# Softmax quotient by a log difference and one exponential, with low parts made a step later

## The diff under test

ScalarE's exponential of minus the log and GpSimd's second multiplication go. Instead VectorE reads the score again from PSUM, scales it and subtracts the log of the running sum (written over `sums`); ScalarE takes one exponential of that difference with the attention bias, which is the quotient, into `w`; GpSimd multiplies the keys by it. The score bank is now free only after that subtraction (`diff_done`). GpSimd makes the low parts of xd and z in the step after the one in which they were made before, ScalarE casts the high part of xd at the start of the following step, and the orders of the four engines' lists are changed: TensorE turns both halves back right after the first score, before the second score and the keys. The first steps (k = -1, 0, 1) are reordered to suit; the lists of steps 0 and 1 of VectorE and ScalarE are left out below, except for the last lines of step 1, which stand interleaved with the old list of the loop (added lines ahead of `+ if k > 1:` and `+ if 1 < k < B:` belong to step 1).

```diff
--- before.py
+++ after.py
@@ -229,9 +229,9 @@
         w_done = sem("w_done")
         sum_done = sem("sum_done")
         lns_done = sem("lns_done")
-        inv_done = sem("inv_done")
+        diff_done = sem("diff_done")
+        share_done = sem("share_done")
         keys_done = sem("keys_done")
-        kw_done = sem("kw_done")
         pin_done = sem("pin_done")
         pooled_done = sem("pooled_done")
         attn_done = sem("attn_done")
@@ -472,7 +472,7 @@
                         wait(pe, z_done, k + 2)
                         wait(pe, zlo_first, 2 * (k + 1))
                     elif k == 0:
-                        wait(pe, w_done, 2)
+                        wait(pe, diff_done, 2)
                     turn_tiles(T if f == 0 else G[2], [z[:, (k + 1) % 2, j, f * P:(f + 1) * P] for j in range(J)], zt_done)
 
                 def turn_back(pair):
@@ -496,7 +496,7 @@
                             if k == 0:
                                 pe.wait_ge(s_wlo[ATT], 1)
 
-                        wait(pe, w_done, 2 * (n - 1) + 1 + h)
+                        wait(pe, diff_done, 2 * (n - 1) + 1 + h)
                         product(G[2 * h], ATT, h, z_turned[:, k % Z_RING], att_done)
 
                 def key(h):
@@ -551,10 +551,10 @@
                     turn_weights(VAL, G[3])
                     score(1)
                     turn_z(0)
-                    turn_z(1)
                     key(0)
                     pe.wait_ge(s_wlo[KEY], 1)
                     turn_weights(FFN, F[1])
+                    turn_z(1)
                     key(1)
                 if k == 1:
 
@@ -568,15 +568,11 @@
                     feed(1)
                 if 2 <= k < B:
                     score(0)
+                    turn_back(0)
+                    turn_back(1)
+                    score(1)
                     key(0)
-                    score(1)
-                    if k == 2:
-                        key(1)
-                        turn_back(0)
-                    else:
-                        turn_back(0)
-                        key(1)
-                    turn_back(1)
+                    key(1)
                     value(0)
                     value(1)
                     feed(0)
@@ -621,16 +617,16 @@
                             wait(act, *z_landed(n, k))
                         copy(z_parts[:, k % 2, 0], z[:, k % 2], zhi_done)
 
-                def z_high_off():
+                def z_high_made():
 
                     wait(act, z_done, 3)
                     copy(z_parts[:, 0, 0], z[:, 0], zhi_done)
 
-                def d_high(off=1):
-                    if runs(n, off):
-                        m, i = n + off, (k + off) % 2
-                        wait(act, xd_done, m + 1)
-                        wait(act, d_in[i], 16 * (m // 2))
+                def d_high():
+                    if runs(n, 0):
+                        i = k % 2
+                        wait(act, xd_done, n + 1)
+                        wait(act, d_in[i], 16 * (n // 2))
                         copy(d_parts[:, i, 0], xd[:, i], dhi_done)
 
                 def weight(h):
@@ -638,7 +634,7 @@
                         if k == 0 and h == 0:
                             act.wait_ge(s_coef, 1)
                         wait(act, att_done, 2 * n + 1 + h)
-                        wait(act, kw_done, n - 1)
+                        wait(act, pin_done, n - 1)
                         act.activation(w[:, k % 2, h], G[2 * h][:], ACT.Exp, bias=att_bias[:, h:h + 1],
                                        scale=att_scale[:, h:h + 1]).then_inc(w_done, 1)
 
@@ -654,10 +650,10 @@
                         wait(act, sum_done, 2 * n + 1 + h)
                         act.activation(sums[:, k % 2, h], sums[:, k % 2, h], ACT.Ln).then_inc(lns_done, 1)
 
-                def inv_sum(h):
+                def share(h):
                     if runs(n, 0):
-                        wait(act, lns_done, 2 * n + 1 + h)
-                        act.activation(sums[:, k % 2, h], sums[:, k % 2, h], ACT.Exp, scale=-1.0).then_inc(inv_done, 1)
+                        wait(act, diff_done, 2 * n + 1 + h)
+                        act.activation(w[:, k % 2, h], sums[:, k % 2, h], ACT.Exp, bias=att_bias[:, h:h + 1]).then_inc(share_done, 1)
 
                 def normalise(j):
                     if runs(n, 2):
@@ -713,51 +709,50 @@
...
-                if k > 1:
-                    weight(0)
-                    normalise(0)
-                    normalise(1)
-                    take_keys(0)
-                    d_high()
-                    weight(1)
-                    log_sum(0)
-                    inv_sum(0)
-                    take_keys(1)
-                    log_sum(1)
-                    inv_sum(1)
+                    share(0)
+                    share(1)
                     normalise(2)
                     normalise(3)
                     z_high()
                     guess()
+                if k > 1:
+                    d_high()
+                    weight(0)
+                    normalise(0)
+                    normalise(1)
+                    log_sum(0)
+                    weight(1)
+                    guess()
+                    take_keys(0)
+                    share(0)
+                    normalise(2)
+                    log_sum(1)
+                    take_keys(1)
+                    share(1)
+                    normalise(3)
+                    z_high()
 
             steps(act, step)
 
@@ -841,15 +836,9 @@
 
                 def weigh_keys():
                     if runs(n, 0):
-                        wait(pool, w_done, 2 * n + 2)
                         wait(pool, keys_done, 2 * n + 2)
-                        pool.tensor_tensor(keys[:, i], keys[:, i], w[:, i], ALU.mult).then_inc(kw_done, 1)
-
-                def divide():
-                    if runs(n, 0):
-                        wait(pool, kw_done, n + 1)
-                        wait(pool, inv_done, 2 * n + 2)
-                        pool.tensor_tensor(keys[:, i], keys[:, i], sums[:, i], ALU.mult).then_inc(pin_done, 1)
+                        wait(pool, share_done, 2 * n + 2)
+                        pool.tensor_tensor(keys[:, i], keys[:, i], w[:, i], ALU.mult).then_inc(pin_done, 1)
 
                 def normalise():
 
@@ -863,27 +852,16 @@
                     quantise(0)
                     dequantise(0)
                     split_bias()
+                    d_low(0)
+                    quantise(1)
                     weigh_keys()
-                    divide()
-                    quantise(1)
+                    dequantise(1)
+                if k > 0:
+                    z_low(1)
                     d_low(0)
-                if k == 1:
-                    z_low(1)
-                    dequantise(0)
-                    weigh_keys()
-                    divide()
-                    quantise(1)
-                    d_low(0)
-                    dequantise(1)
-                    z_low()
-                    d_low(1)
-                if k > 1:
                     quantise()
                     dequantise()
-                    d_low()
                     weigh_keys()
-                    divide()
-                    z_low()
 
             steps(pool, step)
 
@@ -1060,8 +1038,14 @@
                         if h == 0 and k > 1 and runs(n, AHEAD):
                             wait(dve, bn_done, J * (n + AHEAD + 1))
                         wait(dve, w_done, 2 * n + 1 + h)
-                        wait(dve, pin_done, n - 1)
+                        wait(dve, share_done, 2 * (n - 2) + 1 + h)
                         dve.tensor_tensor_scan(sums[:, k % 2, h], w[:, k % 2, h], zeros, 0.0, ALU.add, ALU.add).then_inc(sum_done, 1)
+
+                def subtract_log(h):
+                    if runs(n, 0):
+                        wait(dve, lns_done, 2 * n + 1 + h)
+                        dve.scalar_tensor_tensor(sums[:, k % 2, h], G[2 * h][:], att_scale[:, h:h + 1], sums[:, k % 2, h],
+                                                 ALU.mult, ALU.subtract).then_inc(diff_done, 1)
 
                 def pool_keys(h):
                     if runs(n, 0):
@@ -1157,80 +1141,84 @@
...
-                if 1 < k < B:
-                    refine(4, 1)
-                    tile_stats()
-                    sum_weights(0)
-                    tile_mean_var()
-                    finish(0)
-                    sum_weights(1)
-                    finish(1)
-                    attend(0)
-                    attend(1)
-                    block_max()
                     block_scale(0)
                     radicand(0)
                     block_scale(1)
                     radicand(1)
                     block_scale(2)
                     halve()
+                    pool_keys(0)
                     refine(0)
+                    pool_keys(1)
+                    for s in range(1, 5):
+                        refine(s)
+                if 1 < k < B:
+                    tile_stats()
```

(85 more changed lines are left out.)

## The computation

```python
xn = _layernorm(x, axis=-1)
x = x + _L0_attn_ref(xn, ...) + _L0_ffn_ref(xn, ...)

# _L0_attn_ref: a second layer norm, then
keys = jnp.einsum('bsd,ed->bse', h, Wk) + bk
values = jnp.einsum('bsd,ed->bse', h, Wv) + bv
key_att = jnp.einsum('bsd,ed->bse', keys, Wka) + bka
keys_weight = jnp.exp(key_att / jnp.sqrt(jnp.asarray(d_model, h.dtype)))
keys_weight = keys_weight / jnp.cumsum(keys_weight, axis=1)
pooled_keys = jnp.cumsum(keys_weight * keys, axis=1)
return pooled_keys * values

# _L0_ffn_ref: xn in blocks of 32 rounded to an fp6 grid (xd), the weight too (wd)
out = xd @ wd.T + bias
```

## The kernel as it stood

| | |
|---|---|
| median of 3 runs | 514.21 us (513.66 to 514.64) |
| profiled execution | 512.9 us, span 511.1 us |
| TensorE matmul busy | 416.1 us (81%), 2293 instructions |
| VectorE busy | 369.3 us (72%), 771 instructions |
| ScalarE busy | 299.1 us (59%), 479 instructions |
| GpSimd busy | 417.7 us (82%), 215 instructions |
| mean granted TensorE clock | 0.957 |
| HBM read, written | 18.22 MB, 16.78 MB; 68 GB/s over the span |

### Profiler output for the unedited kernel

One profiled execution on the slowest core, in us unless ns is written; L12 is line 12 of the kernel. 1 busy time (PEld: TensorE's weight loads), 2 busy tenths in 40 slices (PEclk: granted clock), 3 DMA queues, 4 the chain that ended last, 5 costly groups with the idle time before them and its releaser, 6 DMA issues. The chain is left out here.

```text
span 511.1 us, 7626 instructions
## 1 busy us (share of the span) xinstructions
PE 416.1 (81%) x2293; PEld 236.9 (46%) x2293; DVE 369.3 (72%) x771; ACT 299.1 (59%) x479; POOL 417.7 (82%) x215
## 2 busy tenths in 40 slices
PE   4883759988977989879879889797879889777995
PEld 2541425544544545445444445454445445444463
DVE  3889757687767787877777687767777876565664
ACT  3375265557765565676755566775655577765540
POOL 4488788898888888988888889888888988888851
PEclk9996969998999999989999999899999989999999
DMA  5805196555666555556665555566645344557442
GB/s 166 276 1 110 37 238 145 124 133 134 153 164 164 130 133 133 132 134 159 164 164 123 129 135 133 136 164 164 160 86 124 94 96 100 125 123 124 83 124 82
DMA packets 165395, 67.75 MB, mean 133 GB/s; under 512 B 131200, under 2 KB 165376, under 8 KB 165376
## 3 DMA queue, kind: packets, MB, share of 16 engines
q1 hardware_dynamic: 165376, 67.52, 55.3%
HBM read 18.22 MB, written 16.78 MB: 68 GB/s over the span
## 5 line engine op out<-in xcount | busy, mean ns | idle before, releaser
L445 PE MATMUL product<-z_turned,w_hi 128*128 128x512 f16 x320 | 126.1, 394 | 17.5 <-ACT keys L649 16.0
L446 PE MATMUL product<-z_turned,w_hi 128*128 128x512 f16 x320 | 125.6, 393 | 0.0
L1064 DVE TENSOR_TENSOR_SCAN sums<-w,zero_bank 128x512 f32<-128x512 f32 x64 | 77.9, 1217 | 65.3 <-ACT w L642 60.9
L447 PE MATMUL product<-z_turned,w_lo 128*128 128x512 f16 x320 | 124.8, 390 | 0.0
L598 ACT ACTIVATE d_parts<-xd 128x1024 f16<-128x1024 f32 x32 | 33.8, 1056 | 132.1 <-POOL xd L828 132.1
L834 POOL TENSOR_TENSOR d_parts<-xd,d_parts 128x1024 f16<-128x1024 f32 x32 | 68.1, 2129 | 36.3 <-ACT d_parts L598 36.3
L1069 DVE TENSOR_TENSOR_SCAN pooled<-keys,zero_bank 128x512 f32<-128x512 f32 x64 | 75.2, 1209 | 28.9 <-POOL keys L852 28.5
L846 POOL TENSOR_TENSOR keys<-keys,w 128x1024 f32<-128x1024 f32 x32 | 75.7, 2364 | 18.7 <-ACT keys L649 18.7
L852 POOL TENSOR_TENSOR keys<-keys,sums 128x1024 f32<-128x1024 f32 x32 | 75.4, 2357 | 2.5
L457 PE MATMUL result_bank<-bias_rows,ones 128*128 128x512 bf16 x64 | 25.2, 393 | 62.6 <-DVE xs L1084 62.6
L465 PE MATMUL result_bank<-w_lo,d_turned 128*128 128x256 f16 x256 | 74.0, 289 | 0.0
(11 more groups left out here) (108 smaller groups left out, 647.8 us busy)
## 6 DMA issues: line engine op xcount, KB each, us to landing
xs<-in_L_attn_hidden_states SPq DMA_DIRECT2D x32, 512.0 KB, 4.3
result<-xs SPq DMA_DIRECT2D x31, 512.0 KB, 3.0
d_turned<-d_parts SPq DMA_TRANSPOSE x32, 4.8
result<-xs SPq DMA_DIRECT2D x2, 256.0 KB, 2.2
z_turned<-z_parts SPq DMA_TRANSPOSE x30, 4.4
wka_nat<-in_L_attn_Wka SPq DMA_DIRECT2D x1, 256.0 KB, 2.7
w_nat<-in_L_attn_Wk SPq DMA_DIRECT2D x1, 256.0 KB, 3.0
w_nat<-in_L_ffn_weight SPq DMA_DIRECT2D x1, 256.0 KB, 5.0
```

The costliest lines, as they stand in the source:

```text
L445: pe.matmul(bank[:], w_hi[m][:, f, rows], turned[:, 0, :, f], start=(f == 0), stop=False)
L446: pe.matmul(bank[:], w_hi[m][:, f, rows], turned[:, 1, :, f], start=False, stop=False)
L447: last = pe.matmul(bank[:], w_lo[m][:, f, rows], turned[:, 0, :, f], start=False, stop=(f == H - 1))
L1064: dve.tensor_tensor_scan(sums[:, k % 2, h], w[:, k % 2, h], zeros, 0.0, ALU.add, ALU.add).then_inc(sum_done, 1)
```

## Forecast, written ahead of the run

GpSimd was taken to pace the 14.68 us step; afterwards VectorE's 12.6 us plus 0.3 us of waits gives 12.9. Over about 30 steps, 1.78 x 30 = 53 us, so 514.2 - 53 = 461 us, between 449 and 480.

## Timing with the edit

Faster: a run takes 7.8% less time than it did.

The changed kernel takes 473.86 us (473.21 to 475.44); the ratio to before is 0.922 (0.920 to 0.925), so it is faster by 7.8%. Its profiled span is 472.6 us, at a mean granted clock of 0.955 (0.957 before).

A forecast was written before the change was run, and what follows sets the result against it.

The forecast's parts named there:

- GpSimd paces the step.: Steady loop before the change: GpSimd sets the 14.68 us step, nearly all busy, with waits of only 1.29 and 0.46 us.
- The longer wait: GpSimd's 1.29 us wait per step for ScalarE's high part; it should go, as d_low now follows d_high by part of a step.
- 2.35 us less work and the vanished waits: GpSimd in each step: losing the second multiplication, 2.35 us, and the 1.29 us wait leaves it needing about 10.5 us.
- VectorE goes to 12.6 us and a step takes 12.9 us with 0.3 us of waits.: Steady loop after: VectorE rises from 11.1 to 12.6 us, becoming fullest; 0.3 us of uncovered waits makes 12.9 instead of 14.68.
- 0.74 us was read from the nearest operation: VectorE's two added two-input passes over a PSUM bank per step: about 0.74 us each.
- the old one's 0.63: ScalarE in each step: only swaps one exponential for another, 0.63 us each.
- TensorE, equally full by the forecast: Steady loop after: TensorE needs 12.6 us a step, beside VectorE's 12.6 us.
- dips of the clock: Granted clock, 0.90 in one stretch against 0.99 in another: with GpSimd's slack gone, dips would show in the step, widening the range upwards.
- every step was taken to be alike: Whole loop: 12.9 us a step over about 30 steps, saving 1.78 us each, 53 us.
- The head: Start of the kernel, before the steady loop: taken as unchanged, like the tail.
- The other side: score bank and handoffs: Score bank across three in-order queues: 2.2 us of new VectorE waits, a 14.8 us step, about 518 us; slower 0.05.

## Looking back

### Why the prediction was right in direction and 13 us too low

**The main cause of the gain.** The change is faster (514.1 to 473.9 us) because it took the second multiplication out of a closed ring of waits: key multiplication on GpSimd, pooling scans, statistics and sums on VectorE, log and key eviction on ScalarE, back to the next step's multiplication. With the new lists, the guess of the root moved to a harmless place and the arithmetic as the only difference, the kernel took 499.3 us with two multiplications and 457.0 us with one and the subtraction; the ordinary step went from 14.22 to 12.77 us. The two rings, read piece by piece, account for that. Without the second multiplication the ring is 2.44 us shorter; from the log to the next multiplication it is 0.88 us longer, as the subtraction and the quotient stand there; between the two sums it is 0.12 us longer; together 1.44 us less.

The new order is the condition. It alone gave 14.6 us (499.3 against 513.9 us), and the new arithmetic in the old loop order made the kernel slower, 550.7 us, since the multiplication then waited for a chain that began with GpSimd's own dequantisation (a step of 15.8 us). In numbers: 513.9, less 14.6 for the order, less 42.3 for the arithmetic, plus 16.9 for a new stall, is 473.9 us.

Not all of the 42.3 us is the ring. About 31 us of it fall into the steps in which VectorE also makes the statistics of later tiles, 8 us into the last six, where there are none left to make, and the rest into the head and the end. In those six GpSimd with two multiplications worked without a wait, 12.85 us a step, and with one multiplication most of them took 11.2 us: there it is GpSimd's load that the change relieved.

**"GpSimd paces the step."** Right for the kernel before: a step of 14.67 us with 12.8 us of GpSimd work and two waits of 1.29 and 0.46 us. The longer wait is GpSimd's own work come back: ScalarE casts the high part only when GpSimd has dequantised, and GpSimd needs the high part next:

```profile
232.50 1.06 ACT L598 ACTIVATE d_parts<-xd 128x1024 f16<-128x1024 f32 x1 [3.87 <-POOL xd L828]
```

That wait did go, as predicted. But that 2.35 us less work and the vanished waits are the gain was, in the steps with statistics, the wrong currency. When an operation of 1.9 us that nobody waits for was put back on GpSimd in each step, the changed kernel took 474.8 us, which the noise doesn't tell from the 473.9 us without it. Work counts where it stands in a ring, not by the engine's sum. Had GpSimd's load alone been the limit in these steps, the new order with two multiplications would have run them at about 12.9 us; it ran them at 14.2 us.

**"VectorE goes to 12.6 us and a step takes 12.9 us with 0.3 us of waits."** The ordinary step is 12.75 to 12.81 us, close to the forecast, in part by luck: VectorE is busy 12.05 us in it (12.2 on average with the fourth steps), not 12.6, and idle 0.7 us, not 0.3. The subtraction takes 0.738 us where 0.74 us was read from the nearest operation; ScalarE's new exponential takes 0.717 us where the prediction kept the old one's 0.63. An added pass on VectorE lengthened the step by all of its 2.4 us, in a single run. VectorE's list ends together with the ring: after the scales of the quantisation VectorE goes on at 241.68 us, GpSimd's multiplication having ended at 241.66 us. Which of the two comes first isn't settled. TensorE, equally full by the forecast, was not the limit there: in the ordinary step from 239.28 to 252.03 us it was busy 11.86 of 12.75 us at full clock. In the last steps the step fell to 11.7 us, and there TensorE was busy without a gap:

```profile
400.00:440.00 40.00, 40.00 (x251) 24.77 (x249) 36.56 (x49) 31.13 (x46) 35.84 (x18) 1.00 0.55 122
```

That is a window of 40 us of the changed kernel: busy time of PE, PEld, DVE, ACT, POOL, then the granted clock, 1.00 or 2.4 GHz. The prediction had feared that dips of the clock would show in the step once GpSimd had no slack. They left no mark on the steps: of the long ones with the guess, one had a mean granted clock of 1.00 and took 15.43 us, another had 0.86 and took 15.44 us.

**The step that failed: every step was taken to be alike.** The prediction allowed 12.9 us for all. In every fourth step the change put ScalarE's guess of the root ahead of the key eviction, the first quotient and the second log, while the radicand it needs comes from VectorE after the second sum. ScalarE waits 2.20 us for VectorE, then VectorE waits 2.85 us for ScalarE, and the pair of steps takes 28.6 us instead of twice 12.77. With the guess behind the second quotient the kernel took 457.0 us, 16.9 us less. That one term is larger than the 12.9 us by which the forecast of 461 us missed. The rest went the other way: the last six steps ran at 11.2 to 11.8 us instead of 12.9. So without the stall the forecast would have been 4 us too high. The head was longer, the third multiplication starting at 76.8 instead of 74.9 us, where the prediction had left it unchanged.

**"The other side: score bank and handoffs."** The prediction's rival was that the score bank, held until the subtraction, and the handoffs between in-order lists would put 2.2 us of waits into each step. The score bank cost nothing that the trace shows in ordinary steps. Handoffs between ScalarE and VectorE did cost, but at the guess of the root, which the rival didn't name.

### What to carry to other kernels

Follow a multi-engine pipeline as a ring from one instruction to the same one of the next step, and price a removed operation by its place in it; then reorder the lists so that the new ring closes without a list standing in the way. Do it again for stretches where the steps hold other work: here the last six had another limit. Unroll what happens only every fourth step as a case of its own: an in-order list that stops there for another engine holds up everything behind it. And test reorder and arithmetic apart: here the reorder alone left the time as it was (+0.4%), the arithmetic alone cost 7.2%, and both together took 7.8% off.

### What the hardware showed that was not expected

When VectorE was given one more pass in each step, with both tensor inputs in SBUF, that pass took 2.44 us next to a GpSimd operation and 0.72 us when GpSimd was idle; the same operation with one input in PSUM, the subtraction of the change, took 0.738 us with GpSimd at work. In one step of the kernel with the added pass, GpSimd's operation ended at 238.35 us and the pass at 238.91 us, and GpSimd's next operation took 2.36 us instead of 1.92. That is as if the pass stood still until GpSimd was done, and GpSimd then until the pass was.

The Trainium skill, "SBUF — State Buffer", section "SBUF: two separate sides", states it as a rule: a VectorE operation with two SBUF inputs and a GpSimd operation that reads SBUF take a shared port pair as "an **exclusive lock**, not a bandwidth split", and the later one blocks. The trace agrees, 2.44 us against 0.72. It would also be why the change can afford its pass on VectorE, which reads the score from PSUM; no run here has the subtraction read both inputs from SBUF.

A GpSimd multiplication of 128x1024 float32 took 1.895 us when both inputs were the same tensor and the output another one, and 2.36 us with two different inputs, written over the first; no run here shows which of these differences it is.
